# Where an audio tower's ring loads, first gathers and patch bias are issued

## The chip, the cores and the metric

One Trainium2 chip, one of its cores. The metric is device time in microseconds (us) of one launch. The kernel is written in Bass: each engine (TensorE, VectorE, ScalarE, GpSimd and SyncE; PE, DVE, ACT, POOL and SP in the rows) has an instruction stream of its own, they meet only at semaphores, and each stream runs strictly in its written order. SP's stream consists of waits, register loads and DMA issues.

## The reference, cut to what matters

```
h = patches(x) @ W.T + b                 # 64 x 63 patches of 128 samples, stride 64; model width 512
h = h + attention(layernorm(h))          # 3 heads of full width, softmax, mean over heads, fc
xn = layernorm(h)
scores = softmax(xn @ gate_w); sel = top_2(scores + expert_bias)
out = silu(xn @ sw1) * (xn @ sw3) @ sw2                       # shared FFN, every token
out[token] += expert_ffn(sel)(xn[token] * top_score)          # 8 experts, 2 for each token
h = h + out
```

All arithmetic is fp32. The kernel splits many operands in a high and a low part and multiplies the parts (hi by hi, hi by lo, lo by hi).

## The kernel before

**Start.** `tokW` (256 KB) and the 512 bias words `tokb` go to `A_T`, a bias word in each partition of each of four column groups, by two DMAs at the head of SP's queue. Then come nine attention matrices of 1 MB each. PE forms a mean over `A_T` (line 1372), DVE centres it, and PE multiplies the attention matrices by it (line 1383).

**Token stage.** 32 tiles of 128 tokens, one after the other. A step i works on attention of tile i+1 and the shared FFN of tile i. The patches of a tile are loaded to `next_patches`, transposed by PE (line 1444, the wait stands just before), and copied by POOL (line 572). In each step one of 32 blocks of the routed experts' weights is brought in (`block_in`, 704 KB), split by ACT (line 777) and POOL (line 567, semaphore `c_lo`), and stored as two parts in DRAM (`parts_out`, 1408 KB). SP's loop is a list written by hand: patches, parts out, block in, store of `xn`, store of `acc`, and at the end of a step, from step 24 on, loads of `ring`, the SBUF buffer of the experts' split weights. `load_matrix(e, m)` loads matrix m of expert e: four DMAs of 448 KB, or five for m = 2. Expert 1 (in the order that the kernel chooses) is loaded in steps 24, 25 and 26, and both up matrices of expert 0 in step 28. The loop ends after step 28. Behind it the last tile's patches are loaded in two pieces, 127 rows and then one row, the second issued once the first has landed.

**Routing.** POOL scatters a slot entry for each token and choice to two lists in DRAM. `known_lists` (step 25, behind `block_in`) reads the first 512 entries of each list by SP, and POOL waits for both reads (`s_first`) before it starts on step 26, since the scatters that follow change the lists. POOL's first operation of a step is a power (line 557) that PE's score products (line 1492) depend on through DVE (line 1052). In SP the steps' stores wait for DVE: `store_xn` for line 1134, `store_acc` for line 917.

**Change of stage.** After step 30 one last FFN tile (31) is left without attention. Its products stand in PE's stream between the first routed slot tiles, whose tokens are the known ones. POOL gathers slot tile 0's rows into `xn` and tile 1's into `x_aside`; since `xn` holds tile 31's rows, the first gather waits until these are stored and transposed. Then 70 slot tiles follow: transposes, up products with w1 and w3, transposes of the hidden rows, down product, and a scatter with addition to the output.

## Time and profile before

| | |
|---|---|
| time, median of 3 runs | 1163.97 us (1162.81 to 1167.74) |
| the profiled execution's own time | 1164.39 us |
| its span, first to last instruction | 1162.7 us |
| mean granted TensorE clock | 0.988 of full |
| PE, DVE, ACT, POOL busy | 96%, 51%, 31%, 38% of the span |
| DMA | 184.82 MB, mean 159 GB/s |

The span is what the profiler saw of one execution; 1.7 us of that execution lie around it. All stretches below are in us from the start of the span. Idle time of an engine matters only where another engine, here PE, waits for it.

### The profile page before, as it was taken

To read this page: it belongs to the slowest core of one execution; us is meant where nothing else is said; L and a number is where in the kernel's file an instruction comes from. 1 tells how busy PE (TensorE), PEld (TensorE's weight loads), DVE (VectorE), ACT (ScalarE), POOL (GpSimd) and SP (SyncE) were. 2 spreads that over 40 slices of the span, in tenths; PEclk is the share of its full clock that TensorE was granted. 3 is DMA by queue.
4 is the path that set the end of the run, shared out by engine and by line. 5 is a ranking of instruction groups with operands and counts; after the bars stand their busy time and mean duration, and the time that the engine had idled before them with its cause. 6 is when DMAs were issued, how large, how long until landed. Compare 5 with 4: busy or idle time off the path is not lost.

```text
span 1162.7 us, 22378 instructions
## 1 busy us (share of the span) xinstructions
PE 1121.0 (96%) x6491; PEld 968.8 (83%) x6492; DVE 598.2 (51%) x1667; ACT 357.3 (31%) x886; POOL 444.9 (38%) x607
## 2 busy tenths in 40 slices
PE   8999999999999998996899999999999999999995
PEld 8878888888888876785788888888888888888884
DVE  0366777877777776774653333333333333333332
ACT  2234444444444443342212121212121212121211
POOL 1233334444444344452443433333333333333332
PEclk9999999999999999898999999999999999999998
DMA  9416555555555557667369433333399433333372
GB/s 334 197 51 214 190 180 190 177 190 177 190 190 190 190 190 255 234 233 253 105 213 334 81 64 63 64 66 61 66 320 350 88 63 63 63 63 63 63 244 37
DMA packets 74687, 184.82 MB, mean 159 GB/s; under 512 B 10908, under 2 KB 31928, under 8 KB 70422
## 3 DMA queue, kind: packets, MB, share of 16 engines
q1 hardware_dynamic: 56342, 146.09, 36.6%
q0 software_dynamic: 18304, 38.24, 16.8%
q8 instruction: 19, 0.31, 0.1%
q14 instruction: 22, 0.18, 0.0%
HBM read 101.63 MB, written 82.64 MB: 158 GB/s over the span
## 4 chain that ended last, share of the span: by engine, by line
PE 87%; DMA 4%; DVE 4%; issue 2%; SPq 1%; ACT 1%; POOL 1%; DVEq 0%; POOLq 0%; ACTq 0%
PE bank L1415 16%; PE bank L1416 15%; PE bank L1419 14%; PE bank L1433 12%; PE bank L1437 6%; PE bank L1425 3%; PE bank L1383 3%; PE bank L1594 3%; DMA small<-in_x 2%; PE bank L1438 2%; PE bank L1434 2%; PE bank L1482 2%; PE bank L1476 1%; PE bank L1528 1%; PE bank L1500 1%
## 5 line engine op out<-in xcount | busy, mean ns | idle before, releaser
L1415 PE MATMUL bank<-ring,xnT_hl 128*128 (+1 forms) x560 | 210.8, 376 | 0.7 <-ACT xnT_hl L813 0.7
L1416 PE MATMUL bank<-ring,xnT_hl 128*128 (+1 forms) x560 | 203.4, 363 | 0.0
L825 ACT ACTIVATE hT_hl<-bank 128x512 fp32r<-128x512 f32 x70 | 42.0, 600 | 338.3 <-PE bank L1426 338.3
L1232 DVE TENSOR_TENSOR hT_hl<-bank,hT_hl 128x512 fp32r<-128x512 f32 x70 | 48.4, 691 | 184.7 <-ACT hT_hl L825 184.7
L567 POOL TENSOR_TENSOR blk_hl<-cutting,blk_hl 128x1408 fp32r<-128x1408 f32 x31 | 99.5, 3209 | 104.2 <-ACT blk_hl L777 92.0
L1419 PE MATMUL bank<-ring,xnT_hl 128*128 (+1 forms) x560 | 135.1, 363 | 0.0
L1433 PE MATMUL bank<-ring,hT_hl 128*128 (+1 forms) x420 | 115.0, 409 | 0.9 <-ACT hT_hl L825 0.9
L1415 PEld LDWEIGHTS bank<-ring,xnT_hl 128*128 128x128 f32 x560 | 105.7, 189 | 10.1 <-issue 0.9
L1416 PEld LDWEIGHTS bank<-ring,xnT_hl 128*128 128x128 f32 x560 | 105.7, 189 | 8.6
L1419 PEld LDWEIGHTS bank<-ring,xnT_hl 128*128 128x128 f32 x560 | 105.0, 188 | 7.2 <-DVE xnT_hl L1227 0.3
L1415 PE MATMUL bank<-shared,xnT_hl 128*128 128x456 f32 (+1 forms) x256 | 101.8, 398 | 0.5 <-ACT xnT_hl L830 0.5
L1416 PE MATMUL bank<-shared,xnT_hl 128*128 128x456 f32 (+1 forms) x256 | 95.1, 372 | 0.0
L642 POOL DMA_INDIRECT rows_out<-acc,s_idx x35 | 56.3, 1607 | 88.8 <-DVE acc L1223 47.8
L642 POOL DMA_INDIRECT rows_out<-y_other,s_idx x35 | 56.2, 1606 | 84.6 <-DVE y_other L1223 46.3
L548 POOL DMA_INDIRECT slots<-cutting x64 | 64.3, 1004 | 60.3 <-DMA slots<-cutting 47.5
L1433 PEld LDWEIGHTS bank<-ring,hT_hl 128*128 128x128 f32 x420 | 73.7, 189 | 13.2 <-issue 1.1
L813 ACT ACTIVATE xnT_hl<-bank 128x512 fp32r<-128x512 f32 x70 | 42.0, 600 | 125.6 <-PE bank L1594 125.6
L618 POOL COPY g_idx<-slot_idx 128x1 uint32 (+1 forms) x68 | 18.4, 270 | 125.8 <-PE bank L1594 120.4
L1419 PE MATMUL bank<-shared,xnT_hl 128*128 128x456 f32 (+1 forms) x256 | 63.7, 370 | 0.0
L765 ACT ACTIVATE ex<-s,small 128x63 f32<-128x63 f32 x96 | 41.3, 431 | 67.0 <-DVE small L1076 67.0
L1437 PE MATMUL bank<-ring,hT_hl 128*128 (+1 forms) x210 | 60.4, 396 | 0.0
L1211 DVE SCALAR_TENSOR_TENSOR act<-bank,score,gate_t 128x64 f32<-128x64 f32 x70 | 19.9, 284 | 74.9 <-PE bank L1419 74.9
(290 smaller groups left out, 2267.0 us busy)
## 6 DMA issues: line engine op xcount, KB each, us to landing
expert_parts<-blk_hl SPq DMA_DIRECT2D x32, 1408.0 KB, 5.8
ring<-expert_parts SPq DMA_DIRECT2D x64, 448.0 KB
cutting<-in_wpack SPq DMA_DIRECT2D x32, 704.0 KB
ring<-expert_parts SPq DMA_DIRECT2D x24, 512.0 KB, 12.1
xn_rows<-xn SPq DMA_DIRECT2D x32, 256.0 KB, 5.3
rows_out<-acc SPq DMA_DIRECT2D x32, 256.0 KB
fold<-in_WqT SPq DMA_DIRECT2D x3, 1024.0 KB, 9.4
fold<-in_WkT SPq DMA_DIRECT2D x3, 1024.0 KB, 16.0
```

What stands on the lines that cost most here:

```text
L548: pool.indirect_dma_start(out=slots_dram[k][:, :], out_offset=bass.IndirectOffsetOnAxis(ap=where[n][:, t, k:k + 1], axis=0), in_=entry[n][ ...
L567: nc.gpsimd.tensor_tensor(blk_hl[:, 1, :], blk_raw, part(blk_hl, 0), ALU.subtract).then_inc(c_lo, 1)
L642: pool.indirect_dma_start(out=out[:, :], out_offset=bass.IndirectOffsetOnAxis(ap=s_idx[c][:, 0:1], axis=0), in_=y_sb[c][:], in_offset=None ...
L765: ins = A(ex[:, h, :], s1[:, h, :], ACT.Exp, bias=nmx[:, h:h + 1], scale=rscale[:, 0:1], accum_out=esum[:, h:h + 1])
L813: A(xgT_hl[:, 0], bank[0][:].rearrange("p (k t) -> p k t", k=KT), ACT.Copy).then_inc(R["e_xsb"], 1)
L825: A(rhT_hl[:, 0], bank[3][:].rearrange("p (k t) -> p k t", k=KT), ACT.Copy).then_inc(R["e_htsb"], 1)
L1232: V.tensor_tensor(rhT_hl[:, 1], bank[3][:].rearrange("p (k t) -> p k t", k=KT), part(rhT_hl, 0), ALU.subtract).then_inc(R["e_hlo"], 1)
L1415: MM(dst, x[0], w[0], start=start and n == 0, stop=False)
L1416: MM(dst, x[0], w[1], start=False, stop=False)
L1419: ins = MM(dst, x[1], w[0], start=False, stop=stop and n == len(pairs) - 1)
L1433: MM(dst[:], hT[:, 0, k, :], w2(k, m), start=k == 0 and m == 0, stop=False)
L1437: MM(dst[:], hT[:, 1, k, :], w2(k, 0), start=False, stop=False)
```

## The change

- `tokb` is no longer scattered word by word. ACT's queue loads it as four rows of 128, PE transposes them to bank 1, and DVE copies them to `A_T`. SP's second DMA goes away.
- In SP's loop the ring loads and `known_lists` stand directly behind the patches' load, ahead of `parts_out`. There is one matrix a step: expert 1 in steps 24, 25 and 27, the lists in step 26, expert 0's first matrix in step 28. Expert 0's second matrix stands behind the last tile's two patch loads. POOL's wait for the lists stays before its step 26.
- Slot tiles 0 and 1 are gathered into `x_known0` and `x_known1`, both in memory of `F_hl`, once tile 31's `h2` product is done. The wait for all 32 stores of `xn` moves behind these gathers and four list scatters.
- PE's and DVE's order at the change of stage is changed: slot tile 0's w3 product and slot tile 1's transposes come ahead of the last shared down product, and DVE's routing arithmetic is moved ahead of some of its other work.

```diff
             for i in range(TILES - 3):
                 patches_in(i + 2)
-                parts_out(i)
-                block_in(i + 1)
-                if i == SEEN + GROUP + 1:
+                if i in LOADS_IN:
+                    load_matrix(1, LOADS_IN.index(i))
+                if i == LISTS_IN:
                     known_lists()
-                store_xn(i + 1)
-                store_acc(i)
-                if LAST_TWO <= i < LAST_TWO + 3:
-                    load_matrix(1, i - LAST_TWO)
                 if i == TILES - KT:
                     sp.wait_ge(s_cut, 16 * (TILES - KT))
                     load_matrix(0, 0)
-                    load_matrix(0, 1)
+                parts_out(i)
+                block_in(i + 1)
+                store_xn(i + 1)
+                store_acc(i)
...
             sp.dma_start(next_patches[P - 1:P, :], patch_rows(last + P - 2, 1)).then_inc(s_patch, 16)
+            load_matrix(0, 1)
...
-            pool.wait_ge(s_xnst, 16 * TILES)
-            pool.wait_ge(T["t_xtps"], TILES)
+            pool.wait_ge(s_xnst, 16 * SEEN)
+            pool.wait_ge(T["t_h2ps"], TILES)
             gather(0, 0, first=True)
-            pool.wait_ge(T["t_h2ps"], TILES)
             gather(0, 1, first=True)
...
             list_out(LOOPED + 2, 4, range(4))
+            pool.wait_ge(s_xnst, 16 * TILES)
             gather(1, 0)
...
+            act_e.dma_start(bias_rows, tokb.rearrange("(k p) -> k p", p=P)).then_inc(s_rows, 16)
...
-            add_stream(f)
-            route_places(LOOPED + 4, 6, 1, at=7, rank=RANK + 2 * EXPERTS)
-            route_entries(LOOPED + 4, 6, 1)
             gate(0, 0)
+            route_places(LOOPED + 4, 6, 1, at=7, rank=RANK + 2 * EXPERTS)
             x_lo(1)
+            route_entries(LOOPED + 4, 6, 1)
+            add_stream(f)
...
+            pe.wait_ge(s_rows, 16)
+            pe.wait_ge(s_pc, 2)
+            nc.tensor.transpose(bank[1][:, 0:KT], bias_rows, ident[0:KT, 0:KT]).then_inc(s_rows_ps, 1)
+            pe.wait_ge(s_tok, 16)
+            pe.wait_ge(s_col, 1)
...
             up(0, 0, 0, bank[1], R["e_h1ps"])
+            weights_in(1, 1)
+            pe.wait_ge(T["t_hlo"], f + 1)
+            up(0, 0, HID, bank[2], R["e_h3ps"])
+            transpose_rows(0, 1, x_known[1])
+            rank_products(LOOPED + 4, to=7, rank=RANK + 2 * EXPERTS)
             pe.wait_ge(T["t_htsb"], f + 1)
             down_products(bank[6], hT_hl, lambda k, m: sw2_hl[m][:, k, :],
-                          lambda: pe.wait_ge(T["t_hlo"], f + 1)).then_inc(T["t_ops"], 1)
-            rank_products(LOOPED + 4, to=7, rank=RANK + 2 * EXPERTS)
-            weights_in(1, 1)
-            up(0, 0, HID, bank[2], R["e_h3ps"])
-            transpose_rows(0, 1, x_aside)
+                          lambda: None).then_inc(T["t_ops"], 1)
```

## Rows read from the trace of the kernel before

**Rows 1.** The page, part 1: busy time, share of the span, instructions.
```profile
PE 1121.0 (96%) x6491; PEld 968.8 (83%) x6492; DVE 598.2 (51%) x1667; ACT 357.3 (31%) x886; POOL 444.9 (38%) x607
```

**Rows 2.** Waits of PE, whole span: us in total, times, longest.
```profile
PE bank L1444 <- DMA small<-in_x: 11.2, 3, 9.5
PE bank L1492 <- DVE small L1052: 4.3, 1, 4.3
```

**Rows 3.** Timeline of PE, last patches: start, us, what, idle before.
```profile
523.58 0.40 PE L1546 MATMUL bank<-tail,y 100*128 100x512 f32 x1
533.52 0.47 PE L1444 MATMUL bank<-ident,small 128*128 128x128 f32 x1 [9.54 <-DMA small<-in_x]
```

**Rows 4.** Timeline of SP, its DMA issues in steps 23 and 28.
```profile
413.61 0.43 SPq L339 DMA_DIRECT2D small<-in_x  x1
...
513.70 0.34 SPq L348 DMA_DIRECT2D rows_out<-acc  x1
515.53 6.68 SPq L392 DMA_DIRECT2D ring<-expert_parts  x8
522.32 0.44 SPq L425 DMA_DIRECT2D small<-in_x  x1
532.29 0.23 SPq L427 DMA_DIRECT2D small<-in_x  x1
```

**Rows 5.** Windows: length, PE busy, clock, DMA share, GB/s; the last two with all engines.
```profile
417.50:418.00 0.50, 0.50 (x4) 1.00 0.06 13
...
528.00:529.00 1.00, 0.00 (x0) 0.00 (x0) 0.00 (x0) 0.00 (x0) 0.00 (x0) 0.50 0.48 170
...
531.00:532.00 1.00, 0.00 (x0) 0.00 (x0) 0.00 (x0) 0.00 (x0) 0.00 (x0) 0.50 0.06 14
```

**Rows 6.** Timeline of SP, DVE, POOL and PE around step 26, and the lists' landing.
```profile
456.25 0.36 SPq L361 DMA_DIRECT2D cutting<-in_wpack  x1
457.99 2.86 SPq L405 DMA_DIRECT2D turning<-slots  x2
...
DMA to landing us min/median/max: 3.7/4.3/4.8
...
459.31 0.68 DVE L917 TENSOR_TENSOR acc<-bank,h 128x512 f32<-128x512 f32 x1
...
464.28 0.54 POOL L557 TENSOR_TENSOR small<-small 128x1 f32<-128x1 f32 x1 [7.51 <-DMA turning<-slots]
...
465.20 0.48 PE L1492 MATMUL bank<-small 128*64 128x64 f32 x4 [4.31 <-DVE small L1052]
```

**Rows 7.** Windows behind three stalls: length, busy by engine, clock, DMA share, GB/s.
```profile
465.00:475.00 10.00, 9.80 (x55) 8.54 (x56) 7.42 (x30) 3.80 (x11) 5.45 (x4) 0.67 0.55 184
...
533.50:536.50 3.00, 2.98 (x8) 2.40 (x9) 0.81 (x1) 0.45 (x2) 1.87 (x3) 0.52 0.73 300
...
563.80:567.20 3.40, 3.37 (x13) 3.19 (x14) 1.58 (x5) 1.99 (x3) 2.43 (x3) 0.51 0.20 63
```

**Rows 8.** Timeline of POOL, DVE and PE at the change of stage.
```profile
553.73 0.96 POOL L548 DMA_INDIRECT slots<-cutting  x1 [0.31 <-issue]
560.57 1.00 POOL L622 DMA_INDIRECT xn<-xn_rows,slot_idx  x1 [5.88 <-DMA xn_rows<-xn]
...
560.50 0.61 DVE L1254 SCALAR_TENSOR_TENSOR act<-bank,gate_t 128x448 f32<-128x448 f32 x1
...
563.83 1.09 PE L1594 MATMUL bank<-ident,xn 128*128 128x128 f32 x4 [4.06 <-issue]
...
565.70 0.71 PE L1415 MATMUL bank<-ring,xnT_hl 128*128 128x448 f32 x1
...
575.62 0.44 PE L1415 MATMUL bank<-ring,xnT_hl 128*128 128x448 f32 x1 [0.73 <-ACT xnT_hl L813]
```

**Rows 9.** Timeline of SP and PE at the start.
```profile
1.34 0.50 SPq L322 DMA_DIRECT2D cutting<-in_tokb  x1
...
9.02 32.40 PE L1383 MATMUL bank<-cutting,fold 128*128 128x129 f32 x288 [2.80 <-DMA fold<-in_WqT]
```

More of the change, by code:

```diff
@@ L53 @@
 LAST_TWO = TILES - 2 * KT
+LOADS_IN, LISTS_IN = (LAST_TWO, LAST_TWO + 1, LAST_TWO + 3), LAST_TWO + 2
+assert LISTS_IN == SEEN + GROUP + 2
 REGION = TILES
@@ L182, in audio_tower @@
         sw1g_hl, sw3_hl, sw2_hl = zip(shared_part(0), shared_part(1))
-        F_hl, x_aside = in_ring(2 * HEADS * DIM, ("F_hl", [P, 2, HEADS, DIM], f32r), ("x_aside", [P, DIM], f32))
+        F_hl, *x_known = in_ring(2 * HEADS * DIM, ("F_hl", [P, 2, HEADS, DIM], f32r), ("x_known0", [P, DIM], f32),
+                                 ("x_known1", [P, DIM], f32, DIM))
         tokWT_hl = in_ring(2 * DIM, ("tokWT_hl", [P, 2, DIM], f32r))
@@ L226, in audio_tower @@
         ex = sb("ex", [P, HEADS, SEQ])
+        bias_rows = ex[:].rearrange("p h s -> p (h s)")[0:KT, 0:P]
         mixw = in_ring(HEADS * P, ("mixw", [P, HEADS, P], f32))
@@ L278, in audio_tower @@
         s_pc = sem("s_pc")
+        s_rows, s_rows_ps, s_col = sem("s_rows"), sem("s_rows_ps"), sem("s_col")
         s_dv = sem("s_dv")
@@ L320, in _ @@
             sp.dma_start(A_T[:, :, 0:PATCH], tokW.rearrange("(k p) q -> p k q", p=P)).then_inc(s_tok, 16)
-            with nc.allow_non_contiguous_dma(reason="512 words of bias, one in a channel's partition"):
-                sp.dma_start(A_T[:, :, PATCH:A1], tokb.rearrange("(k p a) -> p k a", p=P, a=1)).then_inc(s_tok, 16)
             for m, w in enumerate((WqT, WkT, WvT)):
@@ L614, in gather @@
                     rows = slot_idx[:, j:j + 1]
-                    to = x_aside if c else to
+                    to = x_known[c]
                 else:
@@ L872, in link @@
                 dve.wait_ge(s_dv, n[0])
-            dve.wait_ge(s_tok, 32)
+            dve.wait_ge(s_rows_ps, 1)
+            V.tensor_copy(A_T[:, :, PATCH:A1], bank[1][:, 0:KT].unsqueeze(2)).then_inc(s_col, 1)
+            dve.wait_ge(s_col, 1)
+            dve.wait_ge(s_tok, 16)
             dve.wait_ge(s_mean, 1)
@@ L1263, in _ @@
             route_choices(LOOPED + 4, 1)
+            gate(0, 0)
+            route_places(LOOPED + 4, 6, 1, at=7, rank=RANK + 2 * EXPERTS)
+            x_lo(1)
+            route_entries(LOOPED + 4, 6, 1)
             add_stream(f)
-            route_places(LOOPED + 4, 6, 1, at=7, rank=RANK + 2 * EXPERTS)
-            route_entries(LOOPED + 4, 6, 1)
-            gate(0, 0)
-            x_lo(1)
             link(V.tensor_tensor(totals[:], cum[:, 0, :], region_at[:], ALU.subtract))
@@ L1282, in _ @@
             link(V.tensor_tensor_scan(ends[:], one8[:], ntiles[:], 0.0, ALU.mult, ALU.add))
-            h_lo(0)
             V.tensor_copy(shifts[:, 0:1], region_of[:, 0:1])
@@ L1290, in _ @@
             V.tensor_scalar(row_idx[:], row_f[:], iota_j[:, 0:1], shifts[:, 0:1], ALU.add, ALU.add).then_inc(r_row, 1)
+            h_lo(0)
             gate(0, 1)
@@ L1312, in _ @@
             V.tensor_scalar(place_free[:], starts[0:1, :], 1.0, None, ALU.add)
+            dve.wait_ge(s_listed, 16 * TOPK)
+            V.tensor_tensor(listed[0:SLOT_TILES, :], listed[0:SLOT_TILES, :], listed_too[0:SLOT_TILES, :],
+                            ALU.add).then_inc(r_both, 1)
             h_lo(1)
@@ L1316, in _ @@
             gate(1, 0)
-            dve.wait_ge(s_listed, 16 * TOPK)
-            V.tensor_tensor(listed[0:SLOT_TILES, :], listed[0:SLOT_TILES, :], listed_too[0:SLOT_TILES, :],
-                            ALU.add).then_inc(r_both, 1)
             x_lo(3)
@@ L1369, in _ @@
             keep_busy(WARM_START)
-            pe.wait_ge(s_tok, 32)
+            pe.wait_ge(s_rows, 16)
[3 more added lines that the diff above has]
+            pe.wait_ge(s_col, 1)
             for k in range(KT):
@@ L1670, in _ @@
             pe.wait_ge(r_where, LOOPED + 3)
-            transpose_rows(0, 0)
+            transpose_rows(0, 0, x_known[0])
             pe.wait_ge(T["t_act"], f + 1)
```

## The prediction

> **What bounds the kernel now.** I read the page's busy times first: PE is busy for 1121.0 of 1162.7 us [rows 1], so only PE's idle time and its slow-clock time can be won. The list of PE's waits comes next [rows 2]. The patches' load costs it 11.2 us in three places, 9.5 of them in one, and a value that comes from POOL through DVE costs 4.3. Third come the timelines around each stall, and of SP and POOL in the same stretch, because these decide when the awaited thing was issued. The windows last, for the clock.
>
> The long patch stall: PE is done with tile 30's products at 523.8 and starts the last tile's transpose at 533.52 [rows 3]. SP issued eight ring loads, 3.6 MB, from 515.53 to 522.21, and only then the 127 patch rows at 522.32; the last row followed at 532.29 [rows 4]. The second stall stands behind the lists' read: POOL waits for it 7.51 us and PE 4.31 [rows 6]. The third is at the change of stage: POOL waits 5.88 us until tile 31's rows are stored, and PE 4.06 us for the gathered rows [rows 8]. Behind slot tile 0 there are no PE stalls of note, so what is gained ahead of it arrives at the end.
>
> **The patches.** Behind the change each patch load of steps 24 to 28 is ahead of the ring loads of its step. A normal one, issued at 413.61 behind the stores, has drained by 417.5, where the DMA share falls to 0.06 [rows 4, 5]; PE wants it some 9 us after its issue. All three waits, 11.2 us [rows 2], should go. For the last tile: SP is free at 514.04 [rows 4], issues the 127 rows at 514.1, and the queue ahead of them (the stores and the block) drains some 3.9 us after the issue, less the patches' own part; I take 517. Then the rows themselves: the DMA share is 0.48 in the window 528 to 529, where the ring loads end, and 0.06, a sixteenth, at 14 GB/s in 531 to 532 [rows 5]. So one engine carries them, from about 528.7 to 532, and 64 KB take about 3.3 us whatever stands ahead. They land near 520.8, the single row is issued, and by 533.52 less 532.29 it takes 1.2 us more [rows 3, 4]: 522.1, against 523.8 when PE wants it. This margin is 1.7 us.
>
> The Trainium skill speaks against a quick last load, too (DMA: Bandwidth & Descriptors, "Why a DMA increments its semaphore by 16 and not by 1"): a transfer over 127 partitions gets one DMA engine, where 128 get sixteen. The trace agrees by its share of 0.06. By the engine rate on that page, about 27 GiB/s, the 64 KB would take an estimated 2.3 us; the windows' 3.3 us decides here, and by the page's figure the margin would be 2.7 us and the sum the same.
>
> The stall also cost clock: from 533.5 to 536.5 the granted clock was 0.52 [rows 7], the 1.2 GHz level after 9.5 idle us, so 3.0 x 0.48 = 1.4 us. **Patches: 11.2 + 1.4 = 12.6 us won.** Bounds: 9.5 (the last load is late by 1.7 and half the clock cost stays) and 12.6.
>
> Cover: the ring loads now delay what follows them in SP's stream. In steps 24, 25, 27 and 28 they take 3 to 4 us of issue in a gap of about 9 us in which SP only waited for POOL (413.61 to the next `parts_out`), so nothing. Expert 0's second matrix is issued from about 522.3 to 525, while POOL's `c_lo` comes at about 523: `parts_out` and `block_in` come some 2 us late. Their next reader is ACT's split (line 777), which then holds ACT back for about 1 us; ACT has idle time before its next operation for PE. Price 0, at most 1.
>
> **The lists.** This edit loses. SP issues them in step 25 now, first at 457.99, both within 2.86 us [rows 6]. Behind the change they stand in step 26, behind `store_xn(26)`, `store_acc(25)` and `patches_in(28)`, but POOL still waits for them before its step 26. `store_acc(25)` needs DVE's line 917, done at 459.99 [rows 6]. Then SP: 0.34 for that issue, 0.43 for the patches [rows 4], 1.38 for the register load (456.61 to 457.99), so the first list goes out at 462.3 and the second at 464.8; it lands 3.7 later [rows 6], at 468.5. Before, the same steps give 460.45 + 3.7 = 464.2, and POOL did start at 464.28. POOL, and behind it DVE's line 1052, PE's line 1492 and ACT's exponentials, are late by 4.3 us; with a queue a little emptier I take 3.9. PE's stall then is over 8 us. The clock gives some back: it was 0.67 on average over 465 to 475 [rows 7], so about 6.6 us at the 1.2 GHz level and 3.3 us lost. The fall came while PE was idle, so a longer idle covers part of the slow time; I take 0.8 back. **Lists: 3.9 - 0.8 = 3.1 us lost**, bounds 1.0 (all 3.3 covered) and 4.3 (none).
>
> **Change of stage.** The two first gathers no longer need `xn`. They need POOL, which is free at 554.7, and tile 31's `h2` product, which is earlier. So the first is issued at 555.0 in place of 560.57, and with the same 3.3 us to PE (560.57 to 563.83) lands by 558.5 to 559.5, ahead of 559.77, where PE stalled until 563.83 [rows 8]. What is late next is DVE: the hidden transposes need line 1254, done at 561.11. From 563.83 to 565.70 three groups took 1.87 us at the slow clock; the two behind DVE take about 0.7 at the fast one, so slot tile 0 starts at 561.8 instead of 565.70: 3.9 us. The slow clock from there to 567.2 (0.51, [rows 7]) cost 0.7. The wait of 0.73 at 575.62 [rows 8] goes as well, since slot tile 1's transposes come ahead of the shared down product, which covers ACT's copy. That is 5.3. The reordered PE work is the same work. POOL's third and fourth gathers are gated by list scatters and by `r_row`; they move 5 to 6 us with the rest, and the last of them lands within about 1 us of need, so I subtract 0.1. **Change of stage: 5.2 us won**, bounds 3.5 (gather beside a busy queue, a late fourth gather) and 6.
>
> **Start.** SP's second issue goes: 0.54 us, from 1.34 to 1.88. PE waits for the first attention matrix at 9.02 [rows 9], so it may come that much earlier. The bias now takes ACT's DMA, a PE transpose and a DVE copy; PE had waited 2.80 us for the matrix when it came [rows 9], and this covers them. Without that cover they would cost about 1 us. **Start: 0.5 us won**, bounds 0 and 0.9.
>
> **The sum.** 12.6 - 3.1 + 5.2 + 0.5 = 15.2 us. The profiled execution took 1164.39, so 1149.2; the median, 1163.97, lies 0.4 lower, so 1148.8. I say **1149**.
>
> **Rivals.**
> - *The slow clock starts anew behind the longer stall.* For it: three stalls were followed by three different lengths at half speed (about 6.6, 3.0 and 3.4 us, [rows 7]), so the length is not settled by the stall's. Then the lists lose 4.3 + 3.3 = 7.6 instead of 3.1: 1153.5.
> - *The last patch load is slow by itself, and the queue was not the reason.* It took 9.9 us from issue to landing [rows 4]. If that is its own time, it lands at 524.1, the last row at 525.3, and PE still waits 1.5 to 2 us, at some clock cost: 1151.5. Against it: the windows show the other engines busy with the ring until within 528 to 529 [rows 5].
> - *DVE bounds the change of stage.* Its routing arithmetic and the slot tiles' low parts stand in one stream. If slot tile 1 or 2 waits for it, or for the fourth gather, only 2 us are left of 5.2: 1152.
> - *Slower than before.* SP's single stream is the mechanism: lists at step 26, with POOL, DVE and PE behind them. It decides from the point where the lists land at about 483, 15 us behind my 468. What they stand behind (`patches_in(28)` needs only step 25's transpose and copy, both done before these lines) makes this unlikely. At 20 us later the time is 1169.
>
> **Chances.** My forecast 0.62; clock anew 0.12; slow last load 0.08; DVE or fourth gather 0.11; two of these together, with little more than 5 us left, 0.04; slower than before 0.03. The own bounds of the terms give 1145 to 1154. With the rivals at 1151.5 to 1153.5 inside, the range is 1144.5 to 1154.5. About 0.5% (5.8 us) is what a measurement of this kernel can tell from no change. Faster by over 0.5% (below 1158.1) holds all but the last two cases: 0.93; within 0.5% 0.04; slower 0.03.
>
> **What would show it.** In the profile after: PE's list of waits without the patches (right), or with 1 to 2 us of them (slow last load). SP's ring loads in groups of four, and a last patch row issued near 521. POOL's wait for the lists 11 to 12 us in place of 7.51, PE's behind it about 8 in place of 4.31; were this wait not longer, the lists' step is wrong and the time near 1146. PE's line 1594 for slot tile 0 without a stall of 4 us. The first attention product near 8.5. The prediction is wrong if a new PE wait of several us shows up in the 70 slot tiles, or if the clock stays at 0.5 for more than 7 us behind step 26.

## The result and the profile after

Five timed runs of the changed kernel gave a median of 1154.95 us (1152.36 to 1156.19), against 1166.06 us (1162.81 to 1167.81) for the kernel before: a ratio of 0.9903, with a 95% interval of 0.9879 to 0.9927. The change is faster by about 1%. The prediction was 1149.0 with a range of 1144.5 to 1154.5. The direction was right; the gain is 11.1 us where 15.2 were forecast, and the median lies 0.45 us above the range. Not all of the distance to 1149.0 is a smaller gain: the forecast started from the 1163.97 us of three runs, and five runs put the kernel before at 1166.06, 2.1 us higher. The profiled executions, 1164.39 and 1153.19 us (spans 1162.7 and 1151.5), give the same gain of 11.2 us.

The page of the changed kernel, part 1, answers to [rows 1]:

```profile
PE 1121.3 (97%) x6492; PEld 969.8 (84%) x6493; DVE 600.9 (52%) x1668; ACT 357.1 (31%) x886; POOL 445.3 (39%) x607
```

PE's work is the same to 0.3 us, so the 11 us came out of its idle time. Its list of waits in the changed kernel (us in total, times, longest) answers to [rows 2]:

```profile
PE bank L1503 <- DVE small L1059: 7.6, 1, 7.6
PE bank L1426 <- ACT YT_hl L784: 2.7, 2, 2.4
PE bank L1539 <- DVE mixw L1094: 2.0, 3, 1.1
PE bank L1605 <- issue: 1.2, 1, 1.2
```

No wait for the patches is left. The wait behind the lists grew from 4.3 to 7.6, and one is new: 2.4 us for `YT_hl`, which ScalarE writes. The wait for the first gathered rows ("issue" in the last line) was 4.1 and is 1.2. (Lines have moved: 1470 is now 1481, 1492 is 1503, 1594 is 1605, 1658 is 1669, ScalarE's 777 and 780 are 781 and 784.)

The list of waits does not give the gain of each part, because a stall can also cost clock and a wait elsewhere may shift. The starts of the same PE instruction in both traces do; such a start is called a landmark below. Each row is a start in us, and the last column says how much of the difference arose since the row above:

| PE instruction | before | after | after − before | step |
|---|---|---|---|---|
| first pooled product that the steady loop repeats | 87.22 | 86.35 | −0.87 | −0.87 (start) |
| pooled product, step 25 | 458.08 | 456.16 | −1.92 | −1.05 (drift −0.35, patches −0.70) |
| pooled product, step 26 | 480.07 | 481.38 | +1.31 | +3.23 (lists) |
| pooled product, step 28 | 511.87 | 511.60 | −0.27 | −1.58 (patches) |
| pooled product, last tile | 537.53 | 526.13 | −11.40 | −11.13 (patches) |
| tile 31's transposes | 553.09 | 546.34 | −6.75 | **+4.65 (not in the prediction)** |
| slot tile 0, first product | 565.70 | 555.59 | −10.11 | −3.36 (change of stage) |
| slot tile 1, first product | 575.62 | 564.06 | −11.56 | −1.45 (change of stage) |

From there on the difference stays between 11 and 12 us, up to the two spans (1162.7 and 1151.5). The sum is −0.9 for the start, −0.35 of drift, −13.4 for the patches, +3.2 for the lists, −4.8 for the change of stage, and +4.65. (The drift is what the difference grew from the first row to the same product at 411.43 and 410.21 us, ahead of everything that was changed but the start.)

The table compares one execution of each kernel, so its small terms need a second look. The profiled executions of the experiments below repeat most stretches. From the pooled product of step 25 to that of step 26, four executions with the old place of the lists took 20.8 to 22.0 us, and eight of orders that read them in step 26 took 23.7 to 25.3; so the +3.2 can be anything from 1.7 to 4.4. The +4.65 is firmer: from the last tile's pooled product to tile 31's transposes the kernel before took 15.6 us, and the changed kernel 20.2 us here and 20.1 in a second profiled execution.

That last term is read in three timelines. ScalarE in the changed kernel (start, duration, what, idle before and its releaser):

```profile
532.51 0.52 ACT L777 ACTIVATE gate_t<-bank 128x448 f32<-128x448 f32 x1
537.62 1.38 ACT L781 ACTIVATE blk_hl<-cutting 128x1408 fp32r<-128x1408 f32 x1 [4.60 <-DMA cutting<-in_wpack]
538.91 0.47 ACT L784 ACTIVATE YT_hl<-bank 128x384 fp32r<-128x384 f32 x1
```

SyncE's DMA issues around it answer to [rows 4]:

```profile
513.87 0.31 SPq L427 DMA_DIRECT2D small<-in_x  x1
521.63 0.23 SPq L429 DMA_DIRECT2D small<-in_x  x1
522.90 3.28 SPq L395 DMA_DIRECT2D ring<-expert_parts  x4
527.03 0.40 SPq L368 DMA_DIRECT2D expert_parts<-blk_hl  x1
528.27 0.37 SPq L364 DMA_DIRECT2D cutting<-in_wpack  x1
...
533.14 2.53 SPq L395 DMA_DIRECT2D ring<-expert_parts  x3
```

And PE, which answers to the end of [rows 3] (the last tile's transpose, now without a wait) and to [rows 8]:

```profile
523.45 0.27 PE L1455 MATMUL bank<-ident,small 128*128 128x128 f32 x1
523.48 1.65 PE L1444 MATMUL bank<-shared,hT_hl 128*128 128x512 f32 x6
...
539.43 0.50 PE L1426 MATMUL bank<-F_hl,YT_hl 128*128 128x512 f32 x1 [2.41 <-ACT YT_hl L784]
...
546.34 0.63 PE L1669 MATMUL bank<-ident,xn 128*128 128x128 f32 x4
...
554.18 0.63 PE L1605 MATMUL bank<-ident,x_known 128*128 128x128 f32 x4 [1.20 <-issue]
...
555.59 0.44 PE L1426 MATMUL bank<-ring,xnT_hl 128*128 128x448 f32 x1 [0.23 <-ACT xnT_hl L817]
```

SyncE is 4 us busy with expert 0's second matrix, so the block of weights for the next tile is issued at 528.27. It is not there until 537.6, over 9 us later, because the matrix's 1.8 MB and the 1.4 MB of `parts_out` stand ahead of it in the queue. ScalarE works in order: its split of the block (line 781) stands ahead of `YT_hl` (line 784), which PE wants. In the kernel before, ScalarE did the split without a wait for the block and still had 1.31 us to spare before `YT_hl`:

```profile
544.12 1.37 ACT L777 ACTIVATE blk_hl<-cutting 128x1408 fp32r<-128x1408 f32 x1
546.80 0.49 ACT L780 ACTIVATE YT_hl<-bank 128x384 fp32r<-128x384 f32 x1 [1.31 <-PE bank L1528]
```

A delay of 1 us would have gone into that slack; 4.6 us did not.

The Trainium skill (DMA: Bandwidth & Descriptors, "Queues, rings and completion order") says that a DMA engine takes the descriptors of one queue in order; this landing agrees with that.

The windows of the changed kernel (length, busy by engine, clock, DMA share, GB/s) show the state of the queue; they answer to [rows 5] and [rows 7]:

```profile
518.00:521.00 3.00, 3.00 (x23) 2.44 (x23) 2.58 (x9) 2.26 (x4) 1.88 (x2) 1.00 0.08 21
524.00:553.00 29.00, 25.35 (x138) 20.78 (x136) 20.89 (x75) 8.40 (x26) 12.22 (x13) 0.94 0.94 325
541.00:544.00 3.00, 3.00 (x9) 2.35 (x8) 2.74 (x7) 0.00 (x0) 1.36 (x1) 0.50 0.50 153
```

The same view of the kernel before:

```profile
524.00:529.00 5.00, 0.00 (x0) 0.00 (x0) 1.04 (x3) 0.00 (x0) 0.00 (x0) 0.71 0.94 340
529.00:534.00 5.00, 0.48 (x2) 0.48 (x3) 0.00 (x0) 0.00 (x0) 0.38 (x2) 0.50 0.05 13
```

Before, the ring's bytes flowed during the patch stall. Now the queue is nearly empty from 518 to 524, while SyncE waits for the 127 rows and PE works, and then its share is 0.94 on average over 29 us, with a dip to 0.50 at 541 to 544; this is the full stretch of the text below. Behind the 2.41 us stall the clock was at the 1.2 GHz level over 541 to 544; it was at 1.00 over the same three microseconds in e1_block_first, which doesn't have the stall.

### The profile page after: what moved, and what is told of

The parts are those of the page before. It is cut to its first block, busy times and chain, and to the rows that moved or that the text cites. A ratio compares the mean times of both kernels' runs of the same rounds, so it can differ in the third digit from the quotient of the medians.

```text
span 1151.5 us, 22384 instructions
## 1 busy us (share of the span) xinstructions
PE 1121.3 (97%) x6492; PEld 969.8 (84%) x6493; DVE 600.9 (52%) x1668; ACT 357.1 (31%) x886; POOL 445.3 (39%) x607
## 4 chain that ended last, share of the span: by engine, by line
PE 91%; DVE 3%; DMA 2%; issue 2%; ACT 1%; SPq 1%; POOL 0%; DVEq 0%; POOLq 0%; ACTq 0%
PE bank L1426 16%; PE bank L1427 16%; PE bank L1430 15%; PE bank L1444 12%; PE bank L1448 6%; PE bank L1436 3%; PE bank L1394 3%; PE bank L1605 3%; PE bank L1449 2%; PE bank L1445 2%; PE bank L1493 2%; PE bank L1539 1%; PE bank L1487 1%; PE bank L1511 1%; PE bank L1437 1%
## 5 line engine op out<-in xcount | busy, mean ns | idle before, releaser
L645 POOL DMA_INDIRECT rows_out<-y_other,s_idx x35 | 56.2, 1605 | 85.0 <-DVE y_other L1230 46.3
## 6 DMA issues: line engine op xcount, KB each, us to landing
fold<-in_WkT SPq DMA_DIRECT2D x3, 1024.0 KB, 16.2
```

The source lines that it names most:

```text
L645: pool.indirect_dma_start(out=out[:, :], out_offset=bass.IndirectOffsetOnAxis(ap=s_idx[c][:, 0:1], axis=0), in_=y_sb[c][:], in_offset=None ...
```

## The experiments

There are eighteen runs in five groups; each group has its own runs of the kernel before. "Span" is that of the profiled execution.

| kernel | median us | kernel before | ratio, 95% interval | span |
|---|---|---|---|---|
| e1_block_first | 1153.25 | 1165.77 | 0.9890, 0.9870 to 0.9910 | 1151.6 |
| e2_lists_step25 | 1153.05 | 1165.77 | 0.9882, 0.9859 to 0.9905 | 1152.3 |
| e3_wait_behind_power | 1146.71 | 1165.77 | 0.9836, 0.9806 to 0.9866 | 1145.7 |
| e4_issue_only | 1153.40 | 1165.77 | 0.9888, 0.9867 to 0.9910 | 1151.7 |
| e5_down_later | 1155.09 | 1165.44 | 0.9898, 0.9873 to 0.9923 | 1155.5 |
| e6_split_rows | 1152.14 | 1165.44 | 0.9881, 0.9855 to 0.9907 | 1149.3 |
| e7_old_sp_order | 1159.72 | 1165.44 | 0.9952, 0.9932 to 0.9971 | 1157.7 |
| e8_split_rows_before | 1165.23 | 1165.44 | 0.9992, 0.9974 to 1.0010 | 1158.6 |
| e9_power_and_rows | 1149.55 | 1165.60 | 0.9865, 0.9831 to 0.9898 | 1149.5 |
| e10_all_three | 1147.35 | 1165.60 | 0.9853, 0.9818 to 0.9889 | 1145.0 |
| e11_more_bytes | 1157.23 | 1165.60 | 0.9940, 0.9909 to 0.9971 | 1154.9 |
| after_again | 1155.44 | 1166.32 | 0.9908, 0.9889 to 0.9928 | 1150.8 |
| e3_again | 1149.07 | 1166.32 | 0.9851, 0.9829 to 0.9873 | 1147.0 |
| e10_again | 1147.95 | 1166.32 | 0.9835, 0.9814 to 0.9856 | 1146.2 |
| e13_power_and_block | 1147.93 | 1166.32 | 0.9843, 0.9823 to 0.9863 | 1145.1 |
| e14_matrix_between | 1153.75 | 1164.33 | 0.9908, 0.9881 to 0.9936 | 1151.4 |
| e15_between_and_power | 1147.36 | 1164.33 | 0.9848, 0.9826 to 0.9870 | 1148.4 |

e12_bias_alone had one execution: 1161.75 us, span 1160.0.

### What the stall at tile 30 is, and whether its removal pays

**e1_block_first** puts the block's issue ahead of the matrix:

```diff
             sp.dma_start(next_patches[P - 1:P, :], ...)
-            load_matrix(0, 1)
             parts_out(TILES - 3)
             block_in(TILES - 2)
+            load_matrix(0, 1)
```

> The changed kernel with expert 0's second matrix issued behind parts_out(29) and block_in(30) instead of ahead of them. Theory (my miss: the ring load delays the block of step 30, and ACT's split waits for it 4.6 us, PE 2.4 us, then 3.5 us of slow clock): ACT's wait at its split of tile 30 and PE's wait for YT_hl vanish, the stretch between tile 30's patch products and tile 31's transposes is 15.5 us as before instead of 20.2, span near 1147. Rival (the stretch is long because DVE and POOL are late there, the lists and scatters being behind): span stays within 1 us of 1151.5.

The rival's number came true. ScalarE's wait for the block and PE's for `YT_hl` are gone, and tile 31's transposes start at 542.3 instead of 546.3: 4.0 us won there. All of it is lost again by slot tile 1, whose transposes start at 560.84 (560.62 in the changed kernel). PE in e1_block_first:

```profile
552.12 1.09 PE L1605 MATMUL bank<-ident,x_known 128*128 128x128 f32 x4 [3.15 <-issue]
...
560.84 0.38 PE L1605 MATMUL bank<-ident,x_known 128*128 128x128 f32 x2
```

Its windows behind that wait:

```profile
546.00:552.00 6.00, 2.97 (x17) 2.66 (x15) 4.53 (x21) 0.64 (x2) 2.15 (x5) 0.95 0.96 322
552.00:558.00 6.00, 5.88 (x20) 5.40 (x21) 3.63 (x16) 3.75 (x4) 2.76 (x4) 0.50 0.10 33
```

The first gather is issued 3.4 us earlier (544.19 against 547.58), but its rows reach PE 7.9 us after the issue instead of 6.6. PE waits 3.15 us in place of 1.20, and that stall is followed by 6 us at the 1.2 GHz level, which the changed kernel doesn't have there. So 4.0 won, 1.9 lost to the longer wait, and 2.3 to the clock. The theory that the 4.65 us could simply be had back fell; the rival's reason, that VectorE and GpSimd are late there, is not what the trace shows either, since the wait at tile 30 is gone.

**e4_issue_only** keeps four issues in the matrix's place, of 4 KB each, and loads the matrix itself behind the block:

```diff
-            load_matrix(0, 1)
+            of = expert_at(0)
+            for k in range(KT): ...
+                sp.dma_start(ring[:, o:o + 8]..., src[:, 2 * HID:2 * HID + 8]).then_inc(s_plast, 16)
             parts_out(TILES - 3)
             block_in(TILES - 2)
+            sp.wait_ge(s_plast, 16 * (1 + KT))
+            load_matrix(0, 1)
```

> The changed kernel with four dummy loads of 32 bytes in each partition (same register load, same number of issues) in the place of expert 0's second matrix, and the matrix itself behind block_in(30). It parts the two ways in which the matrix can delay the block: by its 1.8 MB in the DMA queue, or by its issue time on SP. If bytes: no wait of ACT at tile 30's split, span near 1147 as with the block first. If issue time: parts_out still goes out 3 us behind POOL's split, ACT waits 2 us or more, span 1149 to 1151.5.

ScalarE's wait for the block is 1.7 us; with the matrix's bytes too it is 4.6. So the issues account for 1.7 of it and the bytes for 2.9. The 1.7 us alone don't reach PE: it has no wait for `YT_hl` at tile 30. PE waits 1.6 us for tile 31's `xn` instead, which is another path: VectorE waits 1.2 us for the store of the `xn` before it, which is issued behind the dummy loads and the matrix here. The wait for `x_known` is 3.4 us, and the end is that of e1_block_first.

**e11_more_bytes** adds bytes and hardly an issue:

```diff
             load_matrix(0, 1)
+            sp.dma_start(spare_dram, parts_dram[bass.ds(expert_at(0) * KT, 1)]...).then_inc(s_plast, 16)
```

> The changed kernel with one more transfer of 1.44 MB between two DRAM tensors, whose target nobody reads, behind expert 0's second matrix. It adds one issue of 0.4 us to SyncE and 1.44 MB to the queue, 3.9 us at the 370 GB/s of that stretch. Theory (bytes in the queue bound 524 to 553): ScalarE's wait for its block or the waits for x_known grow by about that, and the span is 3 to 6 us longer, 1154.5 to 1157.5. Rival (it is the issues or the latency of single transfers): span 1151.5 to 1152.5.

ScalarE's waits in it, and below them PE's:

```profile
ACT blk_hl L783 <- DMA cutting<-in_wpack: 7.5, 1, 7.5
```

```profile
PE bank L1428 <- ACT YT_hl L786: 5.6, 1, 5.6
```

7.5 against 4.6 us, and 5.6 against 2.4: 1.44 MB more lengthen the two waits by 2.9 and 3.2 us, and the span by 3.4 (the median by 2.3, in another group of runs).

The stretch from the last tile's pooled product to tile 31's transposes puts these in one row: 15.8 us with neither issues nor bytes ahead of the block (e1_block_first), 17.6 with the issues alone (e4_issue_only), 20.2 with the matrix (the changed kernel), 23.4 with 1.44 MB more (e11_more_bytes). The last step, 3.1 us, is bytes and one issue of 0.6 us. The 1.8 us of e4_issue_only come through the store of `xn`, a path that the changed kernel doesn't have. So PE's stall at tile 30 needs the bytes; the issue time adds 1.7 us to ScalarE's wait, ahead of them.

**e5_down_later** has the order of e1_block_first, and moves expert 0's third matrix behind the last tile's stores:

```diff
             store_acc(TILES - 3)
-            load_matrix(0, 2)
             parts_out(TILES - 2)
             block_in(TILES - 1)
             store_xn(TILES - 1)
             store_acc(TILES - 2)
+            load_matrix(0, 2)
```

> The changed kernel with expert 0's second matrix behind the rows of step 29 and the block's issue of step 30, and expert 0's third matrix moved further, behind step 31's stores. Theory (the DMA queue is the bound of 524 to 553 us): 1.9 MB, worth about 5 us at 370 GB/s, leave the stretch in front of the x_known gathers, so ScalarE's wait of 4.6 us for its block and the wait of 3.2 us for x_known both go; span about 1147 (1145 to 1149), and expert 0's third matrix is still in time, since it is first read some 20 us later. Rival (VectorE and GpSimd set the pace of the last tiles, the queue only looks full): x_known is no earlier, the span stays at 1151 to 1152.

It missed: 1155.09. The wait for `x_known` is 2.5 us, still not gone, since its rows reach PE 7.3 us after the gather's issue beside the third matrix, and two waits are new or longer: 2.5 us for `h` and 1.3 for `xn`, the gathers of slot tiles 3 and 4. Those gathers stand behind GpSimd's scatters of the lists, and now these share the queue with the matrix. One of them held GpSimd for 4.4 us (0.9 in the changed kernel). Moving a transfer out of the full stretch moved the wait into the next.

The profiled execution of this kernel also starts 3.8 us late by its landmark at 414.0 (410.2 in the changed kernel's); with that taken off, its span is 1151.7, the rival's number. The same window at the start shows why, first in e5_down_later, then in the changed kernel:

```profile
46.00:54.00 8.00, 8.00 (x45) 5.16 (x45) 4.88 (x3) 1.69 (x11) 0.00 (x0) 0.57 0.03 8
```

```profile
46.00:54.00 8.00, 8.00 (x56) 4.75 (x56) 5.37 (x7) 3.32 (x16) 0.28 (x2) 1.00 0.03 9
```

PE is granted 0.57 there with no idle time in the window. Seven of the twenty profiled executions of this study have this (e5, e9, e10, e11, e3_again, e10_again, e15), the others don't; their landmark at 410 is 1.8 to 4.3 us late. e3_wait_behind_power and e3_again are the same program, and only the second has it. Four of the seven (e10, e11, e15 and e3_again) also start the attention products at 7.1 or 7.2 us instead of 8.1, as no other execution does; whether the two belong together is open, and what brings the level down was not found. Two executions without it, after_again and e2, are still 1.1 us late at the landmark: their attention products take 33.5 and 33.6 us in place of 32.5. Spans are compared below with that shift taken off where the text says so.

**e14_matrix_between** uses the empty stretch, by issuing the matrix while SyncE would wait for the 127 rows:

```diff
             sp.dma_start(next_patches[0:P - 1, :], ...).then_inc(s_plast, 16)
+            load_matrix(0, 1)
             sp.wait_ge(s_plast, 16)
             sp.dma_start(next_patches[P - 1:P, :], ...)
-            load_matrix(0, 1)
```

> The changed kernel with expert 0's second matrix issued behind the 127 patch rows, but ahead of SyncE's wait for them (the last row is then issued some 3.5 us of issues later or as before, 521.6). In the changed kernel the DMA share is 0.08 and less from 518 to 524 us, because SyncE waits there. Theory (the full stretch from 524 to 553 is bound by its bytes): 1.8 MB move into the empty stretch, ScalarE's wait of 4.6 us for its block goes, and the wait for x_known is no longer than 1.2 us: span 1145.5 to 1147.5, median 1149 to 1151. Rival (the 127 rows, or the last row behind them, are then late again): TensorE waits 1 to 5 us for the patches of the last tile and the span is 1149 to 1154.

The rival came true. ScalarE's wait for the block is gone, and so is PE's for `YT_hl`. But the last row, issued at 521.36, now stands behind the matrix's bytes, and PE waits for it:

```profile
PE bank L1455 <- DMA small<-in_x: 2.6, 1, 2.6
```

With the clock behind it (0.54 over 527 to 530) the last tile is 4.1 us later than in the changed kernel, and tile 31's transposes, at 546.0, are 0.3 us earlier. The span is the same, 1151.4. The stretch between the two is 15.8 us, as in e1_block_first: with the bytes elsewhere the 4.65 us are gone, and the patches took back 4.1.

### The lists

**e2_lists_step25** reads the lists in step 25 again, behind the block, as before:

```diff
-LOADS_IN, LISTS_IN = (...), LAST_TWO + 2
+LOADS_IN, LISTS_IN = (...), LAST_TWO + 1
...
-                if i == LISTS_IN:
-                    known_lists()
...
                 block_in(i + 1)
+                if i == LISTS_IN:
+                    known_lists()
```

> The changed kernel with the lists' read back in step 25, behind block_in(26), all else as changed. Theory (the later place costs 3.2 us net): POOL's wait for the lists falls from 10.2 to about 7 us, PE's from 7.6 to about 4.4, span near 1148. Rival (the slow clock takes it all back, or the lists land late for another reason, the DMA queue): PE's wait shorter, but span within 1 us of 1151.5.

The rival came true: the span is 1152.3. PE's wait is 5.2 us in place of 7.6, and the landmark behind step 26 is 1.3 us earlier although this execution was 1.1 late until then: 2.3 us won against the changed kernel's first profiled execution, and 1.1 against its second, after_again. By tile 31's transposes (545.6 against 546.3) most of it is gone, to waits of 3.3 us for `YT_hl`, 1.8 for `x_known` and 1.2 for `h`. The median is 1153.05, within the interval of the changed kernel's.

**e3_wait_behind_power** leaves the read where it is, and moves GpSimd's wait for it behind that tile's first operation, which doesn't use the lists:

```diff
-            pool.wait_ge(s_first, 16 * TOPK)
             token_tile(i + 2, ...)
...
                     nc.gpsimd.tensor_tensor(rstd[:], varsum[:], neg_half[:], ALU.pow).then_inc(T["t_rstd"], 1)
+                if lists_read:
+                    pool.wait_ge(s_first, 16 * TOPK)
```

> The changed kernel with only POOL's wait for the lists moved behind its first power of step 26, ahead of the scatters that it protects. Theory (the wait costs PE only because the power stands behind it): PE's 7.6 us wait at the score products vanishes and the slow clock with it, some 9 to 10 us; against it POOL's split and patch copy of step 26 come 1 to 2 us late, so the span is 1141 to 1144. Rival (POOL's later work of step 26 becomes what PE waits for): 3 us or more of new waits at tile 27, span 1146 or more.

GpSimd still waits for 8.1 us (10.2 in the changed kernel), but PE has what it needs by then:

```profile
POOL slots L551 <- DMA turning<-slots: 8.1, 1, 8.1
```

PE's waits in the same execution have no line for the lists any more; the three longest between 440 and 620 us are these:

```profile
PE bank L1427 <- ACT YT_hl L785: 2.7, 1, 2.7
PE bank L1606 <- issue: 2.2, 1, 2.2
PE bank L1488 <- DVE xn L1142: 1.6, 1, 1.6
```

The landmark behind step 26 is at 472.7 instead of 481.4, 8.7 us earlier; the span is 5.8 shorter, since the 1.6 us for `xn` and the waits in the full stretch take some back. The span, 1145.7, is 1.7 us above the forecast of 1141 to 1144 and a little below the rival's 1146. Run again on one chip with the changed kernel, **e3_again** was 6.4 us faster than **after_again**:

> The changed kernel with GpSimd's wait for the lists behind the first power of step 26. By the two ledgers 5.8 us faster than the changed kernel: 1147 to 1150. Rival (half of it was a lucky execution): 1150 to 1153.

> The changed kernel once more, on the chip of the next three, so that they can be compared with it. Median 1153 to 1156. If TensorE is granted its lower level around 46 to 54 us in some executions of it too, as in four of the profiled kernels and not in the others, its runs spread over some 4 us, 1151 to 1157.

### The patches' last load

**e6_split_rows** splits the 127 rows into 112 and 15:

```diff
-            sp.dma_start(next_patches[0:P - 1, :], patch_rows(last, P - 1)).then_inc(s_plast, 16)
-            sp.wait_ge(s_plast, 16)
+            sp.dma_start(next_patches[0:112, :], patch_rows(last, 112)).then_inc(s_plast, 16)
+            sp.dma_start(next_patches[112:P - 1, :], patch_rows(last + 112, P - 1 - 112)).then_inc(s_plast, 16)
+            sp.wait_ge(s_plast, 32)
```

> The changed kernel with the last patch load of 127 rows split into 112 and 15 rows. Theory A (the 127-row load runs on one DMA engine, which is why some 20 GB/s flow over 518 to 521): the last row is issued 2.5 to 3.5 us earlier, the ring behind it too, the last patch tiles have no wait either way, and the queue empties some 3 us earlier: span 1148.5 to 1150. Theory B (the patches' load is slow because of what stands in the queue ahead of it, not because of its row count): nothing moves, span 1151 to 1152.

SyncE in it:

```profile
514.02 0.45 SPq L427 DMA_DIRECT2D small<-in_x  x1
514.52 0.87 SPq L428 DMA_DIRECT2D small<-in_x  x1
519.15 0.22 SPq L430 DMA_DIRECT2D small<-in_x  x1
520.41 2.82 SPq L395 DMA_DIRECT2D ring<-expert_parts  x4
```

The last row is issued 2.5 us earlier and the ring with it; the span is 2.2 us shorter at 1149.3, where no wait for patches existed to be shortened. In this execution the earlier bytes are worth nearly their full time. The medians, 1152.14 and 1154.95, point the same way, but they are from different groups of runs and the intervals of their ratios overlap, so the gain is shown by the trace alone.

**e8_split_rows_before** makes the same split in the kernel before.

> The kernel before with its last patch load of 127 rows split into 112 and 15 rows, and nothing else. Theory A (one DMA engine carries the 127 rows): the stall at the last patch tiles, 12.6 us in the trace of before, is shorter by 2.5 to 3.5 us and the span is 1159 to 1160.5. Theory B (the load is slow because the ring's matrices stand ahead of it): the span stays at 1162 to 1163.

In the trace PE's wait for the last patches is 7.0 us in place of 9.5, and their step is 2.3 us shorter (23.4 us between the two pooled products in place of 25.7). The median doesn't show it: 1165.23 against 1165.44, with single runs from 1160.3, the profiled one, to 1166.5. The trace speaks for one engine carrying the rows; the timing leaves open what it is worth there.

### The change of stage and the start

**e7_old_sp_order** keeps everything of the change but SyncE's order (no short diff: the loop and the last matrix's place are those of the kernel before).

> The changed kernel with SyncE's old order of ring loads and lists, keeping TensorE's and VectorE's new order at the change of stage, the two first gathers' own buffers and the patch bias by rows. By the ledger of the two traces this part is worth 4.8 us at the change of stage and 0.9 at the start: span 1157 (1156 to 1158.5). If the change of stage is worth something only because the queue is busier in the changed kernel, the gain is larger or smaller by the wait for x_known: 1154 or 1161.

1159.72 against 1165.44 is 5.7 us, and the prediction's two terms for these parts are 5.2 and 0.5. The span, 1157.7, is the forecast's 1157. PE waits 9.8 us for the last patches again, and 1.1 for `x_known`. From tile 31's transposes to those of slot tile 2 it takes 22.9 us, and e12_bias_alone, with the old order there, 27.9: the change of stage is worth 5.0 us by this pair too. So these parts together gave what was forecast, and the miss lies in SyncE's order: 12.6 − 3.1 = 9.5 us forecast, and 6.2 by the spans of e7_old_sp_order and the changed kernel (4.8 by the medians, which are from different groups of runs).

**e12_bias_alone** puts the bias by rows alone into the kernel before.

> The kernel before with the patch bias by rows on ScalarE's queue, and nothing else. By the ledger the first patch tile starts 0.5 to 0.9 us earlier (its pooling product at 86.3 to 86.7 instead of 87.2), and the span is 1161.8 to 1162.2 if nothing else of it depends on the execution. Rival (the 0.9 at the start is chance between executions): no change at that landmark.

The first weights' product starts as follows in e12_bias_alone, in the changed kernel, and in e8_split_rows_before, which has the old bias load; they answer to [rows 9]:

```profile
8.10 32.49 PE L1391 MATMUL bank<-cutting,fold 128*128 128x129 f32 x288
```

```profile
8.11 32.53 PE L1394 MATMUL bank<-cutting,fold 128*128 128x129 f32 x288
```

```profile
8.21 32.40 PE L1384 MATMUL bank<-cutting,fold 128*128 128x129 f32 x288 [2.19 <-DMA fold<-in_WqT]
```

9.02 us in the kernel before, 8.10 and 8.11 here: 0.9 us, as the theory says, and 0.8 at the first tile's pooled product (52.38 against 53.20). But e8_split_rows_before, with the old bias, starts at 8.21 and has that product at 52.39. Its start is the same program as that of the kernel before, so the rival, chance between executions, can account for 0.8 of the 0.9. What the bias is worth lies between 0.1 and 0.9 us and is not shown.

### Together

**e9_power_and_rows**, **e10_all_three** and **e13_power_and_block** join the wait behind the power (e3) with the split rows (e6), with both the split rows and the block first (e1), and with the block first alone.

> The changed kernel with two edits: GpSimd's wait for the lists behind the first power of step 26, and the last 127 patch rows as 112 + 15. Alone they were worth 5.8 us (span 1151.5 to 1145.7) and 2.2 us (1151.5 to 1149.3). If they lie at different places the span is 1143.5 (1142.5 to 1145). Rival (both only bring work forward against one full stretch of the DMA queue, where the second gain is taken back): the span stays at 1145 to 1146.

With the late start of 4.4 us taken off, e9's span is 1145.1, the rival's number (0.6 below that of e3). The split gives 2.0 us up to slot tile 1, and 1.4 goes to a new wait for the gather of `h`.

> The kernel above with expert 0's second matrix also behind the rows of step 29 and the block's issue of step 30. Theory (the stretch from step 30 to the first slot tiles is bound by the bytes in the DMA queue, which an order can't change): within 1 us of the kernel above. Rival (ScalarE's wait for its block is a loss of its own): 2.5 to 4 us faster than the kernel above, span 1140 to 1141.

Against e9 it was 2.2 us faster on the median, between what the theory and the rival said; the intervals of the two ratios overlap, so this alone doesn't show that the order has a worth of its own.

> Wait behind the power, split rows, and expert 0's second matrix behind the block's issue. With the lower level at 46 to 54 us taken off, its profiled span was 1142.8, against 1145.7 for the wait alone: 2 to 3 us faster than that kernel, 1145 to 1147.5. Rival (bytes in the queue leave nothing to win by order): within 1 us of it.

> The same without the split of the 127 rows. If the queue's bytes bound the stretch, the split, which lets the ring start 2.5 us earlier, is worth 1.5 to 2.5 us also here: 1147 to 1149.5. If with the block's issue ahead of the matrix the split only lengthens the time the queue stands idle ahead of the matrix, it is the same as the kernel above within 1 us.

On one chip: e3_again 1149.07, e10_again 1147.95, e13_power_and_block 1147.93. By the medians the split adds nothing to the block's order, and what the two add to the wait alone is 1.1 us, which these intervals don't tell from nothing. The profiled spans, with the late start taken off, are 1144.8, 1142.9 and 1145.1, so what the split adds is open.

**e15_between_and_power** joins e14 and e3.

> The same with GpSimd's wait for the lists behind the first power of step 26. Theory: the wait alone gave 5.8 us of span and its successor waits (2.7 for YT_hl, 2.2 for x_known) show the full queue again; with the matrix in the empty stretch these go as well: span 1140 to 1142, median 1143 to 1145. Rival (VectorE's xn and the lists bound the steps from 26 on): 1145 to 1147, as the other orders.

1147.36, like the others and as the rival said: the wait of 2.6 us for the last row is there too, and takes back what is gained at tile 30. The best versions lie between 1146.7 and 1149.6, 1.35 to 1.65% faster than the kernel before, and all have the wait behind the power.

## Why the prediction was wrong, by its own steps

**The step that failed** is under "Cover": "Their next reader is ACT's split (line 777), which then holds ACT back for about 1 us; ACT has idle time before its next operation for PE. Price 0, at most 1." The way was named and its size missed. The delay was reckoned as SyncE's issue time alone, and the bytes of the matrix were put at nothing. The issues came 3.7 us behind `c_lo`, not 2, and the block then needed over 9 us to land, because it queues behind the matrix: 4.60 us of waiting on ScalarE, 2.41 on PE, and slow clock behind them, 4.65 us in sum. e4_issue_only parts ScalarE's wait: 1.7 us by the issues, which alone don't reach PE, and 2.9 by the bytes; e11_more_bytes confirms the second part. ScalarE's idle time was there, as the prediction said: 1.31 us before `YT_hl` in the kernel before. It would have covered the 1 us that was forecast.

Without that term the others come to 13.4 + 0.35 + 4.8 + 0.9 − 3.2 = 16.2 us, one above the forecast's 15.2; less 4.65 that is 11.6, beside 11.2 by the spans and 11.1 by the medians. That the median fell outside the range, and not just inside it, is also due to the start from 1163.97 us: from 1166.06 the same 15.2 us give 1150.9, with the range's upper end at 1156.6, and the measured 1154.95 is 4.1 above the 1150.9.

**The patches**, 12.6 us forecast: 13.4 measured. The last row was issued at 521.63 (forecast: near 521) and no wait was left; with the same 1.2 us to land, the margin of 1.7 us was an estimated 0.6. The prediction's working has a gap here, 517 + 3.3 being 520.3 and not 520.8. The rival that the load is slow by itself is excluded as it was priced, by PE's list of waits, but it was mostly right about the load: 7.8 of the 9.9 us remained with no ring loads ahead of it.

**The lists**, 3.1 lost: 3.2 lost. PE waited 7.62 us (forecast: over 8), GpSimd 10.24 (11 to 12), and started at 465.74, 2.8 us ahead of the forecast's 468.5: `store_acc`'s operand was ready 1.8 us earlier (458.2, not 460.0), and the two reads were issued within 1.6 us, not 2.9. The clock was at 0.50 from 463 to 472. These two timelines of the changed kernel, GpSimd and PE, answer to [rows 6]:

```profile
465.74 0.54 POOL L560 TENSOR_TENSOR small<-small 128x1 f32<-128x1 f32 x1 [10.24 <-DMA turning<-slots]
```

```profile
466.66 0.48 PE L1503 MATMUL bank<-small 128*64 128x64 f32 x4 [7.62 <-DVE small L1059]
```

PE's stall grew by 3.3 us where 3.9 were forecast, and the time at the lower clock behind it shrank from 6.6 to about 5.7 us (466.66 to 472.4), which gives back 0.45 us where 0.8 were allowed. The sum is right by luck: two small errors in it cancel, and the executions of the same order differ by 1.5 us in this stretch. What the prediction did not see is that the term was avoidable: one operation's place on GpSimd was worth about 6 us (5.8 by the spans, 6.4 by the medians on one chip).

**The change of stage**, 5.2 won: 4.8. The stall of 4.06 us became 1.20. The forecast had the rows land ahead of need; they reach PE 6.6 us after the issue, beside a DMA share of 0.90, where the prediction took 3.3 from a gather of the kernel before beside a share of 0.37. The bound "gather beside a busy queue" was there, and the value was taken at the wrong end of it.

**The start**, 0.5 won: 0.9 by the two traces, of which 0.8 may be chance (e8_split_rows_before). No run shows this term.

**The rivals.** "DVE or the fourth gather bounds the change of stage" and "the clock anew" did not come about as written. The cause of the miss is one that none of them named. A full queue would have been a rival with a price that could be worked out: 1.8 MB at the 340 GB/s of the first half of the patch stall is an estimated 5.3 us for whatever stands behind it.

**What stays open.** That the gain at tile 30 is taken back at `x_known` is shown by e1_block_first and e4_issue_only, and in what shares, of wait and of clock. That this is due to the bytes of the full stretch alone is not: e14_matrix_between brought the queue's share down to 0.75 over 530 to 550 us and still had a wait of 1.3 us for `x_known`. Such a wait of 1.1 to 1.3 us is in five more executions (the changed kernel's two, e7, e11 and e15), in which the rows took 5.9 to 6.6 us; how much of that is the gather's own time was not separated. Nor is it known why a stall is followed by the lower level in one execution and not in another, or what sets that level at 46 to 54 us in some of them.

## What to carry to other kernels

A load that is moved ahead of others in one engine's queue costs them twice: its issue time, and its bytes, which are then ahead of everything behind it. Here they made 1.7 and 2.9 us of ScalarE's wait. The second part is worked out from the bytes and the rate of the queue, and it matters where the reader behind works in order, with another engine's input behind that read. When a stall is removed, ask what used to flow during it; here it was the ring's 3.6 MB, and the half of them that was put behind the patches came back as a wait of 4.6 us on ScalarE. And before a late transfer is moved, look at where it is waited for: the wait one operation further down gave about 6 us, more than any further reordering of the transfers that was tried. And a gain of less than 1 us, read from one execution of each kernel, is no gain shown: a third execution had most of it without the edit.

## What the runs showed of the hardware

- A load over 127 partitions took 7.8 us from its issue to the next one behind its wait, with a DMA share of 0.08 at 21 GB/s over 518 to 521 us; as 112 and 15 partitions it took 5.1 us, with a share of 0.01 in the same window.
- Waits of like length were followed by the lower clock level in some executions and not in others: 3 us of it behind a stall of 2.41 us at tile 30, 6 us behind one of 3.15 us (e1_block_first), and none behind stalls of 1.20, 2.52 (e5_down_later) and 2.65 us (e3_wait_behind_power at tile 30).
- The clock was at 0.57 in a window of 8 us in which PE was busy throughout (e5_down_later), and at 1.00 in the changed kernel, which is the same up to there. Two executions of one program, e3_again and e3_wait_behind_power, show 0.62 and 1.00.
- A small gather by GpSimd reached PE 3.3 us after its issue beside a DMA share of 0.37 (the kernel before), 5.9 to 6.6 us beside 0.89 to 0.91 (e7, e11, e14 and the changed kernel), and 7.9 us beside 0.97 (e1_block_first).
